# The first attention of a four-layer kernel, rebuilt: scores made once with queries on partitions, shares divided on GpSimd and turned by TensorE

## The chip, the cores and the metric

One NeuronCore of a Trainium2 chip runs the whole program in one launch. The metric is its time on the device in microseconds, the median of several executions. A profile of one execution gives the spans quoted below.

## What is computed

The program is a chain of eight blocks on x of 2 x 1024 x 128 numbers in fp32: four attention-like blocks, each followed by a feed-forward block. The change is in the first one, which the reference has as follows (two batches, 1024 tokens, 16 heads of 64, exact GELU):

```
q, k, v = xn @ Wq, xn @ Wk, xn @ Wv            # by head; q times 1/8
attn = softmax(where(causal, q @ k.T, -max))    # b, 16, 1024, 1024
out = attn @ v
adj = clip(attn + eye, 0, 1)
deg = sum(adj, -1)
feats = v
for l in range(2):
    h = feats @ gnn_w[l] + gnn_b[l]
    feats = gelu(adj @ h / deg + feats)
out = out + feats @ lin_w + lin_b
return layer_norm(out.concat_heads @ Wo, gamma_out)
```

Since every row of attn sums to 1, the diagonal of adj is 1 and deg is 2 minus the row's own share.

## The kernel before

Function l0_attention works unit by unit: a unit is one pair of heads of one batch, 8 for each batch, 16 in all. Each engine has its own instruction queue, written out by hand in first(), body(g, prev, nb), tail() and last(), and semaphores tie them together. While body(g) finishes unit g, it also starts unit u = g + 1 and does the last part (GELU, turning F, mixing) of the unit before. The order within each queue is fixed by the code.

Scores are made with keys on partitions (score, L628): E holds the exponentials of the lower triangle of tiles, by key tile jt, as the aggregation (aggregate, L643) wants them. A softmax needs the maximum of each query's row, though, so the scores are made a first time with queries on partitions (row_part, L576, and its mask, L580), VectorE takes maxima (row_max, L867 to L873, widened at L879), TensorE turns them to lie along the free side (max_rows, L610, copied by ScalarE at L456) and subtracts them from the second scores by one more matmul pass (L633). The scores have three passes, of high and low halves of Q and K in a reduced fp32 form (QH, QL, KH, KL); both heads of the pair use half of the array's rows each.

VectorE caps the block on the diagonal (L887) and takes the diagonal's values (L892). ScalarE exponentiates a piece for both heads in one instruction (L486). The exponentials aren't divided: GpSimd adds them over key tiles (L384), TensorE sums them over partitions (row_sums, L673 to L679) and turns the sums (turn_sums, L687), VectorE makes factors (sums, L908 to L913), takes reciprocals of all sums (inverse, L925), writes the diagonal for the second aggregation (set_own, L931), and GpSimd multiplies the aggregated values by the reciprocals (quotient, L356) and adds the last part (L365). project (L558) and values (L569) multiply in full fp32. product (L695) and mix (L731) apply the small weights, turn_f (L723) transposes F. GpSimd also does the sums for the own token (L389, L392), biases (L350, L400) and out2 (L371). Two PSUM banks `ring` hold projections and scores, two banks `agg` the two halves of an aggregation, `turn` and `prod` are for turned tiles and products.

## Time and profile before

| | us |
|---|---|
| median of three runs | 1900.37 (1896.89 to 1900.47) |
| the profiled execution | 1896.2 |
| its span | 1894.4 |
| the first attention, from its first matmul to its last addition | 31.99 to 1002.3 |
| one unit in the loop | 56.0 |

The page of the profile gives the busy time of each engine over the whole span; other views give it for stretches, by line, by kind of instruction and by wait. PE is TensorE, PEld its loading of weights, DVE is VectorE, ACT is ScalarE, POOL is GpSimd. Waits of an engine that has nothing pressing to do cost nothing, so a wait is to be read together with what the other engines do meanwhile.

### The profile page before, as it was taken

To read this page: it belongs to the slowest core of one execution; us is meant where nothing else is said; L and a number is where in the kernel's file an instruction comes from. 1 tells how busy PE (TensorE), PEld (TensorE's weight loads), DVE (VectorE), ACT (ScalarE), POOL (GpSimd) and SP (SyncE) were. 2 spreads that over 40 slices of the span, in tenths; PEclk is the share of its full clock that TensorE was granted. 3 is DMA by queue.
4 is the path that set the end of the run, shared out by engine and by line. 5 is a ranking of instruction groups with operands and counts; after the bars stand their busy time and mean duration, and the time that the engine had idled before them with its cause. 6 is when DMAs were issued, how large, how long until landed. Compare 5 with 4: busy or idle time off the path is not lost. (4 is left out here: it accounts for less than half of the span.)

```text
span 1894.4 us, 25517 instructions
## 1 busy us (share of the span) xinstructions
PE 1505.1 (79%) x8265; PEld 885.8 (47%) x8265; DVE 1289.5 (68%) x2925; ACT 767.1 (40%) x1180; POOL 857.2 (45%) x564
## 2 busy tenths in 40 slices
PE   3999999999989999999984786955239466667776
PEld 2545555545654555555462454634227322222466
DVE  5477776677747777667738653668653489999744
ACT  1344545444444454544434531322102175545234
POOL 0355565666445656656640010000024209999445
PEclk9799999999999999999987885977559677989868
DMA  1000000000000000000000000000701212222112
GB/s 56 1 7 6 6 6 6 6 0 6 7 2 6 6 6 6 6 6 0 1 1 13 7 1 6 17 14 3 222 14 31 66 44 89 99 84 94 47 47 85
DMA packets 42461, 53.41 MB, mean 28 GB/s; under 512 B 8529, under 2 KB 29930, under 8 KB 42130
## 3 DMA queue, kind: packets, MB, share of 16 engines
q1 hardware_dynamic: 39634, 46.84, 8.0%
q0 software_dynamic: 2752, 5.65, 1.2%
q8 instruction: 38, 0.62, 0.1%
q14 instruction: 37, 0.30, 0.1%
HBM read 42.82 MB, written 9.26 MB: 27 GB/s over the span
## 5 line engine op out<-in xcount | busy, mean ns | idle before, releaser
L486 ACT ACTIVATE l0a_E<-l0a_ring 128x1024 f32<-128x1024 f32 x192 | 150.3, 810 | 187.4 <-DVE l0a_scrap L892 180.4
L384 POOL TENSOR_TENSOR l0a_acc<-l0a_acc,l0a_E 128x1536 f32<-128x1536 f32 (+2 forms) x96 | 200.9, 2093 | 10.4 <-ACT l0a_E L486 1.5
L2791 PE MATMUL mx_ysum<-mx_hst,main_ident 128*128 128x512 f32 x256 | 135.2, 663 | 40.7 <-POOL mx_hst L2910 33.0
L2925 POOL TENSOR_TENSOR mx_dBu<-mx_XI,mx_BB 128x1024 f32<-128x1024 f32 x64 | 139.5, 2208 | 50.0 <-DVE mx_DT L2965 50.0
L643 PE MATMUL l0a_agg<-l0a_E,l0a_VH 128*64 128x512 f32 (+3 forms) x768 | 152.7, 505 | 0.1
L643 PE MATMUL l0a_agg<-l0a_E,l0a_F 128*64 128x512 f32 (+3 forms) x768 | 150.0, 508 | 0.0
L887 DVE TENSOR_TENSOR l0a_ring<-l0a_ring,l0a_cap 128x256 f32<-128x256 f32 x128 | 55.0, 430 | 110.1 <-PE l0a_ring L633 110.1
L2894 ACT ACTIVATE mx_dA<-mx_DT,mx_A 128x512 f32<-128x512 f32 x128 | 88.2, 690 | 96.1 <-DVE mx_hst L3013 96.1
L925 DVE RECIPROCAL l0a_AT<-l0a_RB 128x128 f32<-128x128 f32 x128 | 111.9, 920 | 1.5
L2791 PEld LDWEIGHTS mx_ysum<-mx_hst,main_ident 128*128 128x128 f32 x256 | 51.7, 209 | 107.2 <-issue 51.3
L384 POOL TENSOR_TENSOR l0a_acc<-l0a_E 128x1792 f32<-128x1792 f32 x16 | 64.4, 4027 | 81.1 <-ACT l0a_E L486 81.1
L165 PE MATMUL n_turned<-main_ident,n_xn 128*128 128x128 f32 x96 | 25.9, 456 | 92.0 <-DVE n_xn L135 92.0
L628 PE MATMUL l0a_ring<-l0a_QH,l0a_KH 64*128 64x512 f32 (+3 forms) x384 | 81.4, 420 | 18.8 <-ACT l0a_E L486 17.0
L576 PE MATMUL l0a_ring<-l0a_KH,l0a_QH 64*128 64x512 f32 (+3 forms) x384 | 80.6, 440 | 18.6 <-DVE l0a_mxb L873 5.5
L628 PEld LDWEIGHTS l0a_ring<-l0a_QH,l0a_KH 64*128 64x128 f32 x384 | 36.6, 187 | 109.7 <-ACT l0a_E L486 66.1
L371 POOL TENSOR_TENSOR l0a_S<-l0a_S,l0a_F1B 128x512 f32<-128x512 f32 x32 | 40.9, 1277 | 101.2 <-DVE l0a_S L917 101.2
L3013 DVE TENSOR_TENSOR_SCAN mx_hst<-mx_dA,mx_hst,mx_dBu 128x512 f32<-128x512 f32 x64 | 81.9, 1279 | 3.6
L389 POOL TENSOR_TENSOR l0a_T<-l0a_VW,l0a_small 128x512 f32<-128x512 f32 x32 | 33.3, 1042 | 110.5 <-DVE l0a_small L913 110.5
L576 PEld LDWEIGHTS l0a_ring<-l0a_KH,l0a_QH 64*128 64x128 f32 x384 | 35.4, 187 | 100.9 <-DVE l0a_mx L871 32.3
L871 DVE TENSOR_REDUCE l0a_mx<-l0a_ring 128x2 fp32r<-128x1024 f32 x64 | 78.1, 1220 | 5.4 <-PE l0a_ring L576 5.4
L892 DVE SCALAR_TENSOR_TENSOR l0a_scrap<-l0a_ring,main_ident 128x128 f32<-128x128 f32 x256 | 74.5, 291 | 8.9
L3013 DVE TENSOR_TENSOR_SCAN mx_hst<-mx_dA,mx_dBu 128x512 f32<-128x512 f32 x64 | 76.8, 1199 | 2.7 <-PE mx_ysum L2791 2.7
(520 smaller groups left out, 3731.6 us busy)
## 6 DMA issues: line engine op xcount, KB each, us to landing
mx_BB<-mx_brows SPq DMA_DIRECT2D x32, 512.0 KB, 3.6
l0a_wp<-in_wqkv SPq DMA_DIRECT2D x16, 192.0 KB
moe_rows<-moe_XR SPq DMA_DIRECT2D x2, 1032.0 KB
moe_Wg<-in_f_wg SPq DMA_DIRECT2D x8, 256.0 KB, 5.6
moe_Wu<-in_f_wu SPq DMA_DIRECT2D x8, 256.0 KB, 5.8
moe_Wd<-in_f_wd SPq DMA_DIRECT2D x8, 256.0 KB, 5.8
moe_Y<-rt_zeros SPq DMA_DIRECT2D x2, 1024.0 KB, 11.1
e_back<-moe_Y SPq DMA_DIRECT2D x8, 256.0 KB, 4.9
```

The costliest lines, as they stand in the source:

```text
L384: pool.tensor_tensor(dst, src, E[:, :, ecol[jt]:ecol[jt] + w], ALU.add).then_inc(acc_done, 1)
L486: act.activation(E[:, :, at:at + n], pair(k % 2)[:, :, 0:n], ACT.Exp).then_inc(exp_done, 1)
L576: mm = pe.matmul(pair(r)[:, h, 0:c1 - c0], QH[hi(h), it * P:(it + 1) * P], KH[hi(h), c0:c1], start=True, stop=c1 <= it * P)
L628: pe.matmul(out[:, h, 0:n], a[hi(h), keys], b[hi(h), at], start=a is KH and b is QH, stop=False, skip_group_check=True)
L643: mm = pe.matmul(agg[c][cols, lo - 512 * c:512], feats[:, jt, cols], E[:, h, at + lo:at + hi], start=(jt == 0), stop=(jt == 4 * c + 3), sk ...
L871: dve.tensor_reduce(mx[:, :, it], pair(0)[:, :, :], AX_X, ALU.max).then_inc(max_done, 1)
L892: dve.scalar_tensor_tensor(scrap[:, :], pair(k % 2)[:, h, 0:P], 1.0, ident[:, :], ALU.mult, ALU.mult, accum_out=eii[:, jt, h:h + 1]).then_ ...
L925: dve.reciprocal(AT[:, t], RB[:, t]).then_inc(inv_done, 1)
L2791: mm = pe.matmul(ysum[h][:, c * 512:(c + 1) * 512], ident[:, :], hst[:, k % DEEP, c * 512:(c + 1) * 512], start=(n == 0), stop=(n == NS - ...
L2894: act.activation(dA[:, c * 512:(c + 1) * 512], DT[:, h, b * SEQ + c * 512:b * SEQ + (c + 1) * 512], ACT.Exp, scale=A[:, h, n:n + 1]).then_ ...
L2925: pool.tensor_tensor(dBu[:, k % DEEP, :], du_of(h, b), BB[:, q % 3, :], ALU.mult).then_inc(dBu_ready, 1)
L3013: dve.tensor_tensor_scan(hst[:, k % DEEP, half], dA[:, half], dBu[:, k % DEEP, half], hst[:, k % DEEP, 511:512] if c else 0.0, ALU.mult, A ...
```

## The change

The scores are made once, with queries on partitions, in the same three passes, and the causal mask is added to the same bank. VectorE takes the negated row maximum out of PSUM (row_low), ScalarE uses it as the bias of the exponential and lets it sum its results (exps, one instruction for each head), VectorE takes the reciprocals (row_share), GpSimd multiplies the rows of A by them (shares), TensorE transposes the tiles (turn) and ScalarE and VectorE copy them in turns into E (turn_out). So E holds finished shares; the sums over key tiles, over partitions and the quotient go. The own share is read from E's diagonal (own_share), the factors follow from it (own_factors), and a predicated copy writes 1 there (set_own). project and values multiply high and low halves, three passes for each product, of XH, XL, WH and WL, which are made on ScalarE and GpSimd; XL and XH once for all tokens ahead of the first unit (`pe.wait_ge(x_lo, 2)`). `agg` is one bank now for both halves, and two banks `tr` take turned tiles. first() of each queue now does all of scores(0), and a body ends with the scores of the next unit; SP loads the next weights once w_lo and comp_ready are there. The pieces are by query tile: one for tiles 0 to 3, two for tiles 4 to 7, 12 in all; the turned groups are of two tiles, 20 in all, the even ones copied by ScalarE. The diff, cut to its core (GpSimd and ScalarE, then TensorE, then VectorE):

```diff
+            def shares(u, it):
+                pool.wait_ge(share_done, u * ST + (it + 1))
+                w = (it + 1) * P
+                a = A[:, it % 3, :, 0:w]
+                pool.tensor_tensor(a, a, spread(share[:, it, :], [P, 2, w]), ALU.mult).then_inc(shared, 1)
...
+                pool.wait_ge(small_ready, g * 2 + (c + 1))
+                pool.wait_ge(vw_kept, g * 2 + (c + 1))
+                pool.wait_ge(vb_done, g * 2 + (c + 1))
...
             def body(g, prev, nb):
...
-                    pool.wait_ge(t1a_done, g * 2 + (c + 1))
-                    pool.tensor_tensor(heads8(T, c), heads8(T, c), VB[:, 4 * c:4 * c + 4, :].rearrange("p a (h w) -> p (a h) w", w=DH),
-                                       ALU.add).then_inc(t1_done, 1)
-                pool.wait_ge(own_set, g * 16 + 16)
+                u = g + 1
...
+                    weights_lo(u)
+                own_part(g, 0)
+                own_part(g, 1)
+                if nb is not None:
+                    shares(u, 0)
...
+                first_bias(g, 0)
+                if nb is not None:
...
+                first_bias(g, 1)
+                if nb is not None:
...
+                    keep_vb(u, 0)
+                    keep_vb(u, 1)
+                    shares(u, 4)
+                    shares(u, 5)
...
-                for c in range(2):
...
-                    t = slice(4 * c, 4 * c + 4)
-                    pool.tensor_tensor(F1B[:, t, :], *add_bias(F1[:, t, :], 1), ALU.add).then_inc(f1b_done, 1)
...
-                    pool.wait_ge(t1_done, g * 2 + 2)
-                    keep_vb(g + 1)
+                    shares(u, 6)
+                if prev is not None:
+                    out_sum(g, prev, 1)
                 out2(g, 0)
+                if nb is not None:
+                    shares(u, 7)
...
+            def exps(u, k):
+                it, c0 = pieces[k]
+                act.wait_ge(low_done, u * ST + (it + 1))
+                if c0 == 0:
+                    wait(act, turned, u * NG + through[it - 3] if it >= 3 else u * NG - (NG - through[it + 6 if it < 2 else 5]))
+                n = piece_end(k) - c0
+                sums = total_b[:, it - 4, :] if c0 else total[:, it, :]
+                for h in range(2):
+                    act.activation(A[:, it % 3, h, c0:c0 + n], pair(k % 2)[:, h, 0:n], ACT.Exp, bias=low[:, it, h:h + 1],
+                                   accum_out=sums[:, h:h + 1]).then_inc(exp_done, 1)
+
+            def turn_out(u, n):
+                act.wait_ge(turned, u * NG + (n + 1))
+                dst, src = turned_to(n)
+                act.activation(dst, src, ACT.Copy).then_inc(turned_act, 1)
...
+            def scores(u, g, prev):
...
+                if more:
+                    act.activation(spare[:, :], one[:, 0:1], ACT.Exp)
+                    exps(u, 0)
+                    exps(u, 1)
+                    turn_out(u, 0)
+                    exps(u, 2)
+                    exps(u, 3)
+                if second:
+                    keep_u2(g, 0)
+                if more:
+                    turn_out(u, 2)
+                    exps(u, 4)
+                    exps(u, 5)
+                    turn_out(u, 4)
+                if second:
+                    keep_u2(g, 1)
+                if more:
+                    exps(u, 6)
+                    exps(u, 7)
+                if third:
+                    keep_ft(g, 0)
+                    keep_ft(g, 1)
+                if more:
+                    turn_out(u, 6)
+                    exps(u, 8)
+                    exps(u, 9)
+                if third:
+                    keep_gl(g, 0)
+                if more:
+                    turn_out(u, 8)
+                if third:
+                    keep_gl(g, 1)
+                if more:
+                    turn_out(u, 10)
+                    exps(u, 10)
+                    exps(u, 11)
+                    turn_out(u, 12)
+                    turn_out(u, 14)
+                if second:
+                    keep_ua(g)
+
```

```diff
+                cols = slice(part * P, (part + 1) * P)
+                if part == 0:
+                    pe.wait_ge(w_lo, u + 1)
...
+                    at = slice(b * SEQ + c * 512, b * SEQ + (c + 1) * 512)
+                    pe.matmul(half(dst, c), WH[:, cols], XH[:, at], start=True, stop=False)
+                    pe.matmul(half(dst, c), WH[:, cols], XL[:, at], start=False, stop=False)
+                    mm = pe.matmul(half(dst, c), WL[:, cols], XH[:, at], start=False, stop=True)
...
+            def score(u, *ks):
...
+                for k in ks:
+                    it, c0 = pieces[k]
+                    c1 = piece_end(k)
+                    if k < 2:
+                        pe.wait_ge(vw_kept, u * 2 + (k + 1))
+                    else:
+                        pe.wait_ge(exp_done, u * NEXP + 2 * (k - 1))
+                    out = pair(k % 2)
+                    for a, b in ((QH, KH), (QH, KL), (QL, KH)):
+                        for h in range(2):
+                            mm = pe.matmul(out[:, h, 0:c1 - c0], a[hi(h), it * P:(it + 1) * P], b[hi(h), c0:c1],
+                                           start=a is QH and b is KH, stop=a is QL and c1 <= it * P, skip_group_check=True)
+                    if c1 > it * P:
+                        for h in range(2):
+                            mm = pe.matmul(out[:, h, it * P - c0:c1 - c0], identb[:, :], mask[:, :], start=False, stop=True,
+                                           skip_group_check=True)
+                    mm.then_inc(score_ready, 1)
...
+            def turn(u, *ns):
+
+                for n in ns:
+                    it, jt = groups[n]
+                    pe.wait_ge(shared, u * ST + (it + 1))
+                    wait(pe, turned_dve if n % 2 else turned_act, u * NK + (n // 2))
...
+                        for t in range(jt, min(jt + 2, it + 1)):
+                            at = (2 * h + t - jt) * P
+                            mm = pe.transpose(tr[n % 2][:, at:at + P], A[:, it % 3, h, t * P:(t + 1) * P], ident[:, :])
+                    mm.then_inc(turned, 1)
...
+            def attend(g, c):
...
+                wait_turned(pe, g, through[4 * c + 3])
+                if c == 0:
+                    wait(pe, u2_kept, g * 2)
                 else:
...
+                    pe.wait_ge(ut_kept, g * 2 + 1)
+                for jt in range(4 * c + 4):
+                    mm = aggregate(VH, jt, c)
...
+            def second(g, c, *tiles):
...
+                for jt in tiles:
+                    if jt == 0:
+                        if c == 0:
+                            pe.wait_ge(ut_kept, g * 2 + 2)
+                            pe.wait_ge(gelu1_done, g * 2 + 1)
+                            pe.wait_ge(own_set, g * ST + 4)
+                        else:
+                            pe.wait_ge(u2_kept, g * 2 + 1)
+                    if jt == 4:
+                        pe.wait_ge(gelu1_done, g * 2 + 2)
+                        pe.wait_ge(own_set, (g + 1) * ST)
+                    mm = aggregate(F1, jt, c)
...
+            def scores(u, g, prev):
...
+                more, two, three = u is not None, g is not None, prev is not None
+                if more:
+                    score(u, 0, 1)
+                if two:
+                    second(g, 0, *range(4))
+                if more:
+                    score(u, 2)
+                    turn(u, 0)
+                    score(u, 3)
+                    turn(u, 1)
+                if two:
+                    second(g, 1, 0, 1, 2)
+                if more:
+                    score(u, 4, 5)
+                    turn(u, 2, 3)
+                if two:
+                    second(g, 1, 3, 4, 5)
+                if more:
+                    turn(u, 4, 5)
+                    score(u, 6)
+                if two:
+                    second(g, 1, 6, 7)
+                if more:
+                    score(u, 7)
+                if three:
+                    for c in range(2):
+                        turn_f(g, c, u * NK + 3 if more else g * NK + NK)
+                if more:
+                    if three:
+                        pe.wait_ge(ft_kept, g * 2)
+                    turn(u, 6, 7)
+                    score(u, 8)
+                if three:
+                    pe.wait_ge(s1a_done, g * 2 + 2)
+                    mix(g, 0)
+                if more:
+                    turn(u, 8)
+                    score(u, 9)
+                if three:
+                    mix(g, 1)
+                if more:
+                    turn(u, 9, 10)
+                    score(u, 10)
+                if two:
+                    product2(g, prev, 0)
+                if more:
+                    turn(u, 11)
+                    score(u, 11)
+                if two:
+                    product2(g, prev, 1)
+                if more:
+                    turn(u, 12, 13, 14, 15)
...
             def body(g, prev, nb):
...
+                u, more = g + 1, nb is not None
+                if prev is None:
+                    wait(pe, ft_kept, g * 2)
+                if more:
+                    pe.wait_ge(turned_act, g * NK + 8)
+                    composite(u)
+                attend(g, 0)
+                if more:
+                    pe.wait_ge(comp_hi, u + 1)
+                    pe.wait_ge(comp_lo, u + 1)
+                turn(g, 16, 17)
+                if more:
+                    pe.wait_ge(exp_done, g * NEXP + (NEXP - 2))
+                    if prev is None:
+                        wait(pe, y_kept, 2 * (g // PAIRS))
+                    project(u, ring[0], 0, nb, q_ready)
+                turn(g, 18, 19)
+                if more:
+                    pe.wait_ge(exp_done, (g + 1) * NEXP)
+                    project(u, ring[1], 1, nb, k_ready)
                 product1(g, 0)
-                turn_sums(g)
-                if nb is not None:
-                    values(u, nb)
-                if prev is not None:
-                    pe.wait_ge(s_read, g + 1)
-                    turn_f(g, 0)
-                if nb is not None:
-                    row_scores(u, 0)
+                attend(g, 1)
+                if more:
+                    values(u, nb, 0)
                 product1(g, 1)
```

```diff
+            def row_share(u, it):
+                dve.wait_ge(exp_done, u * NEXP + done_at[it])
+                if it >= 4:
+                    step = Count(dve_step, u * UNIT + (it - 4))
+                    step.then_wait(dve, dve.tensor_tensor(total[:, it, :], total[:, it, :], total_b[:, it - 4, :], ALU.add))
+                dve.reciprocal(share[:, it, :], total[:, it, :]).then_inc(share_done, 1)
...
+            def own_share(g, c):
+                for it in range(4 * c, 4 * c + 4):
+                    wait_turned(dve, g, through[it])
+                    for h in range(2):
+                        wait(dve, own_done, g * 2 * ST + 2 * it + h - 1)
+                        dve.scalar_tensor_tensor(scrap[:, h, :], E[:, h, ecol[it]:ecol[it] + P], 1.0, ident[:, :], ALU.mult, ALU.mult,
+                                                 accum_out=own[:, it, h:h + 1]).then_inc(own_done, 1)
...
+            def own_factors(g, c):
...
+                dve.wait_ge(own_done, g * 2 * ST + (8 * c + 8))
+                wait(dve, s2a_done, g * 2)
+                step.then_wait(dve, dve.tensor_scalar(small[:, 1, s], a, -1.0, 2.0, ALU.mult, ALU.add))
+                step.then_wait(dve, dve.reciprocal(small[:, 0, s], small[:, 1, s]))
+                dve.tensor_scalar(small[:, 2, s], small[:, 0, s], -1.0, 1.0, ALU.mult, ALU.add).then_inc(small_ready, 1)
...
-            def set_own(g):
...
-                        dve.scalar_tensor_tensor(e_tile(h, jt, jt), ident[:, :], small[:, 2, k:k + 1], e_tile(h, jt, jt),
...
+            def set_own(g, c):
+                for jt in range(4 * c, 4 * c + 4):
+                    tile = E[:, :, ecol[jt]:ecol[jt] + P]
+                    dve.copy_predicated(tile, ident[:, :].bitcast(I32).unsqueeze(1).broadcast_to([P, 2, P]),
+                                        spread(one[:, 0:2], [P, 2, P])).then_inc(own_set, 1)
...
             def out1(g, c):
+                scaled(S, g, c, p1_ready, s1a_done)
                 dve.wait_ge(s1a_done, g * 2 + (c + 1))
                 dve.wait_ge(t1_done, g * 2 + (c + 1))
                 dve.tensor_tensor(heads8(S, c), heads8(S, c), heads8(T, c), ALU.add).then_inc(s1_done, 1)
...
+            def scores(u, g):
...
+                if more:
+                    row_low(u, 0, 1)
+                    row_share(u, 0)
+                    row_low(u, 2)
+                    row_share(u, 1)
+                    row_low(u, 3)
+                    turn_out(u, 1)
+                    row_share(u, 2)
+                    row_low(u, 4)
+                    row_share(u, 3)
+                    row_low(u, 5)
+                    turn_out(u, 3)
+                    turn_out(u, 5)
+                    row_low(u, 6)
+                    row_share(u, 4)
+                    row_low(u, 7)
+                    turn_out(u, 7)
+                    row_low(u, 8)
+                    row_share(u, 5)
+                    row_low(u, 9)
+                    turn_out(u, 9)
+                    row_low(u, 10)
+                    row_share(u, 6)
+                if second:
+                    out2(g, 0)
+                if more:
+                    row_low(u, 11)
+                    turn_out(u, 11)
+                    row_share(u, 7)
+                if second:
+                    out2(g, 1)
+                if more:
+                    turn_out(u, 13)
+                    turn_out(u, 15)
...
+                u, more = g + 1, nb is not None
+                if more:
+                    composite_lo(u)
+                own_share(g, 0)
+                own_factors(g, 0)
+                turn_out(g, 17)
                 if more:
                     keep_q_lo(u)
+                turn_out(g, 19)
+                if more:
                     keep_k_lo(u)
...
                 out1(g, 0)
...
-                scaled(S, g, 1, p1_ready, s1a_done)
+                set_own(g, 0)
+                own_share(g, 1)
+                own_factors(g, 1)
                 out1(g, 1)
...
+                set_own(g, 1)
+                scores(u if more else None, g)
```

## Rows read from the trace of the kernel before

**Rows 1.** The page, part 1: busy us of each engine (share of the span) and instructions.

```profile
PE 1505.1 (79%) x8265; PEld 885.8 (47%) x8265; DVE 1289.5 (68%) x2925; ACT 767.1 (40%) x1180; POOL 857.2 (45%) x564
```

**Rows 2.** Windows view, one unit (busy us and instructions, clock); then VectorE's timeline.

```profile
370.70:426.70 56.00, 54.05 (x339) 29.62 (x339) 40.75 (x94) 27.19 (x44) 33.99 (x21) 1.00 0.02 5
...
370.70 0.17 DVE L908 COPY l0a_small<-l0a_turn 128x16 f32<-128x16 f32 x1 [1.72 <-PE l0a_turn L687]
...
426.66 0.17 DVE L908 COPY l0a_small<-l0a_turn 128x16 f32<-128x16 f32 x1 [1.72 <-PE l0a_turn L687]
```

**Rows 3.** Waits over four units: waiter <- releaser: us in total, times, longest us.

```profile
ACT l0a_E L486 <- DVE l0a_scrap L892: 43.7, 28, 2.2
POOL l0a_T L389 <- DVE l0a_small L913: 28.0, 4, 7.0
...
PEld l0a_ring L628 <- ACT l0a_E L486: 15.0, 16, 1.3
```

**Rows 4.** Timeline, TensorE and one ScalarE row: start us, us, engine line op, names, count.

```profile
423.79 1.16 PE L695 MATMUL l0a_prod<-l0a_gnn_lin,l0a_UT 128*128 128x128 f32 x8
...
424.78 1.84 PE L687 MATMUL l0a_turn<-l0a_pick,l0a_RB 128*128 128x2 f32 x16
...
426.49 3.70 PE L569 MATMUL l0a_ring<-l0a_wp,main_xnT 128*128 128x256 f32 x16
...
430.02 0.60 PE L723 MATMUL l0a_turn<-main_ident,l0a_S 128*128 128x128 f32 x4
...
439.89 0.28 PE L580 MATMUL l0a_ring<-l0a_mask,l0a_identb 128*128 128x128 bf16 x2
...
440.10 1.08 PE L643 MATMUL l0a_agg<-l0a_E,l0a_F 128*64 128x512 f32 x4
...
454.55 0.50 PE L628 MATMUL l0a_ring<-l0a_QH,l0a_KH 64*128 64x512 f32 x2
...
455.34 0.40 PE L633 MATMUL l0a_ring<-l0a_top,l0a_part 64*128 64x512 f32 x2
...
455.78 1.03 ACT L486 ACTIVATE l0a_E<-l0a_ring 128x1024 f32<-128x1024 f32 x1 [0.50 <-PE l0a_ring L633]
```

**Rows 5.** VectorE's groups by form, the 16 units: count | busy us, mean ns | idle before.

```profile
L925 DVE RECIPROCAL l0a_AT<-l0a_RB 128x128 f32<-128x128 f32 x128 | 111.9, 920 | 1.5
L892 DVE SCALAR_TENSOR_TENSOR l0a_scrap<-l0a_ring,main_ident 128x128 f32<-128x128 f32 x254 | 74.0, 291 | 8.8
L871 DVE TENSOR_REDUCE l0a_mx<-l0a_ring 128x2 fp32r<-128x1024 f32 x60 | 73.2, 1220 | 5.2 <-PE l0a_ring L576 5.2
L931 DVE SCALAR_TENSOR_TENSOR l0a_E<-main_ident,l0a_small,l0a_E 128x128 f32<-128x128 f32 x256 | 68.6, 345 | 0.0
...
L892 DVE DVE_READ_ACCUMULATOR l0a_scrap<-l0a_ring,main_ident 128x1 f32 x254 | 20.9, 82 | 0.0
```

**Rows 6.** ScalarE's groups by form, the same stretch and columns.

```profile
L486 ACT ACTIVATE l0a_E<-l0a_ring 128x1024 f32<-128x1024 f32 x96 | 98.1, 1024 | 133.3 <-DVE l0a_scrap L892 126.2 <-PE l0a_ring L633 7.0
...
L429 ACT ACTIVATE l0a_T<-l0a_prod,l0a_linb 128x512 f32<-128x512 f32 x32 | 22.1, 691 | 12.1 <-PE l0a_prod L731 12.1
...
L443 ACT ACTIVATE l0a_U<-l0a_agg 128x512 f32<-128x512 f32 x32 | 19.1, 598 | 101.4 <-PE l0a_agg L643 101.4
...
L486 ACT ACTIVATE l0a_E<-l0a_ring 128x256 f32<-128x256 f32 x32 | 12.2, 382 | 18.7 <-DVE l0a_scrap L892 18.7
```

**Rows 7.** GpSimd's groups by form, the same stretch and columns.

```profile
L384 POOL TENSOR_TENSOR l0a_acc<-l0a_E 128x1792 f32<-128x1792 f32 x16 | 64.4, 4027 | 81.1 <-ACT l0a_E L486 81.1
...
L389 POOL TENSOR_TENSOR l0a_T<-l0a_VW,l0a_small 128x512 f32<-128x512 f32 x32 | 33.3, 1042 | 110.5 <-DVE l0a_small L913 110.5
```

**Rows 8.** Windows view of the start of the attention: busy us (x) by engine, then clock.

```profile
42.70:47.20 4.50, 3.00 (x19) 1.39 (x18) 3.00 (x4) 1.09 (x2) 1.27 (x1) 1.00 0.19 58
47.20:55.50 8.30, 6.40 (x26) 3.46 (x26) 7.96 (x12) 0.63 (x1) 0.00 (x0) 0.51 0.00 0
...
61.00:68.00 7.00, 6.31 (x24) 3.24 (x24) 1.03 (x5) 3.27 (x4) 1.19 (x1) 0.51 0.00 0
```

648 lines of the change are left out of this document (222 added, 426 removed).

## The prediction

> **What bounds the kernel now.** I first read the page's engine totals [rows 1]: TensorE (PE) is busy 79% of the span, over stages that the change doesn't touch too. So I went to one head pair (a unit) of the first attention. The copy at L908 recurs every 55.96 us, and in that unit the windows view has PE busy 54.05 us, VectorE (DVE) 40.75, ScalarE (ACT) 27.19, GpSimd (POOL) 33.99, at a granted clock of 1.00 [rows 2]. The waits over four units [rows 3] say the same from the other side: the weight loads of the scores wait for exponentials 3.8 us a unit, while ACT waits 10.9 us and POOL 7.0 us for others. PE sets the pace, and its queue is so ordered that almost every wait of another engine lies beside other PE work. Busy time of pipelined matmuls overstates the work. By spacing I get, for one unit [rows 4]: a pass of a 512-column score piece 0.23 us (the fourth begins 0.79 us after the first, with 0.11 us of lead); 4,608 columns a pass give 1.92 us, four passes 7.7 and the row scores 1.9; 16 masks 1.7; the two aggregations 7.7 each (a column is four passes' worth: 0.86 us for 512); values 3.7, projections 3.4, products 3.9, mixes 1.7, transposes of F 0.5 x 2, row sums 1.7 (1,024 columns at the same rate), turned sums 1.85, turned maxima 1.05 (eight at the spacing of L723, rounded up), composite 0.25. Sum 45 us; the other 11 are short waits and the start of each run of matmuls.
>
> **The change, part by part, for one unit.** PE loses the second making of the scores (1.9 us), the maxima's pass (1.9), the turning of the maxima (1.05), row sums (1.7) and turned sums (1.85), and has projections and values in three fast passes for four slow ones (about 0.8 us each less: 12 matmuls of 0.22 for 3.4 us, 24 of 0.12 for 3.7). That is 10.0 us less. It gains 72 transposes at 0.12 us, the spacing of the four at L723 [rows 4]: 8.6 us. Net -1.4 us: nearly nothing, against the 9,216 extra elements that other engines must carry out of PSUM.
> DVE [rows 5]: gone are 8 caps, 16 diagonals out of the scores, 8 reciprocals of 0.92 and 16 STT of 0.35 (about 23 us with small steps). Added are ten copies out of the turned banks (5.5 us), 16 diagonals out of E at 0.37 with their accumulator read, shares and small factors (5) and eight predicated copies of 256 elements. No row shows a predicated copy; the ends are 0.17 (a 16-element step took 0.17, L908 in [rows 2]) and 0.69 (twice L931), and I take 0.43, between. The sum is 38 for 40.75: less.
> ACT [rows 6]: one exponential for both heads (1.02 at 1,024) becomes two with a bias per partition. From 1,024 and 256 elements the slope is 0.836 ns and the start 0.17 us; a bias column adds 0.09 (L429 against L443); and the accumulator of ACT is in no row: its bounds are 0 and 0.22 us, my value 0.08 to 0.10, that of DVE's read [rows 5]. So a piece of 512 costs 1.45 us where it cost 1.02, one of 128 costs 0.8. Ten copies out of the turned banks add 4.9 us. ACT goes from 27 to about 38 us: not a bound by itself.
> POOL [rows 7]: the sums of exponentials (21 us) go and so does the quotient's first half (2.5); shares times A come: 9,216 elements at 2.0 to 2.25 ns (L389 broadcasts one operand, L384 does not) is 18.7 to 20.7 us, and the low weights about 0.9. 34 becomes about 36 us. The last share, 2,048 elements, takes 4.1 to 4.6 us in one piece; I take 4.5.
> By totals every engine is under 46 us, so only the order can cost. Weight DMAs on SP's queue wait for w_lo and comp_ready for vw_ready and so start earlier, with a unit to land in: nothing. At the start, XH (1.0 us) and two halves of XL on POOL (2.3 each) stand before the first projection: +5 us once.
>
> **The chain.** What is new is that PE can't run ahead: for each query tile the order is PE scores, DVE row maximum, ACT two exponentials, PE next scores in the same ring bank, and from tile 4 on both banks must be reduced before the first exponential. I walked one unit in each queue's written order, t = 0 at score(u,0); durations as above, reductions 1.22 us for 1,024 elements [rows 5], a hand-over 0.05 (L633 ends at 455.74, ACT begins at 455.78) to 0.1 [rows 4].
> (a) DVE arrives from set_own at 3.7, reduces, the exponentials of piece 0 begin at 4.2, and score 2 at 5.05.
> (b) Score 3 is done at 7.75. PE has second(g,1) next, which since there is one agg bank waits for keep_u2(g,0), and that stands on ACT behind the exponentials of piece 3: PE waits 9.2 to 10.95. Scores 4 and 5 stand behind it: ready at 15.3. Exponentials of tile 4 start at 16.9.
> (c) Score 6 waits behind second(g,1,3..5) and two turns, so tile 5's exponentials start at 23.15. PE, after turn_f, waits for keep_ft, which ACT does after them: 23.0 to 26.6. Score 8 is behind that wait; tile 6 starts at 31.95.
> (d) mix(g,1) waits for keep_gl(g,0), behind tile 6's exponentials: PE idle 30.6 to 35.3, with turns 9, 10 and score 10 behind. Tile 7's exponentials: 42.25 to 45.1.
> (e) POOL has shares(6), out_sum and out2 before shares(7), which ends at 50.9; out2(g,1) and the low weights follow, to 53.1, and project(Q) waits for them. PE idles some 2.3 + 2.3 + 1.2 us.
> (f) Turns, both projections, product, the second half of attend (5.5 us), values, product, values: 67.4, the next t = 0. DVE's chain of KL, out1, set_own, own_share, own_factors, POOL's own_part (2.5 us in its way), out1, set_own ends 3.8 us later, which is (a) again.
> So 67.4 us where it is 56.0, of which PE works 44 to 45 and idles 22. PE's busy share, now 54.05 of 56, falls to about two thirds.
>
> **The clock.** The start of this attention shows what such gaps do [rows 8]: from 42.7 to 47.2 PE was busy 3.0 of 4.5 us at 1.00 (2.4 GHz), and then the clock was 0.51 (1.2 GHz) from 47.2 to 68, even while PE was busy 6.3 of 7.0 us. Steps (c) to (e) have gaps of 3 to 5 us. If all of the chain's PE steps behind them ran at half speed, about 8 us of them would double: 0 to +8 us a unit; I take +2, as some gaps are covered by a recovered stretch (attend, 5.5 us without a break). The Trainium skill, "TensorE: Matmul & The Clock Gate", section on HAM oscillation, warns in the same sense that idle gaps between bursts bring the clock back down; by that alone the upper part of this range would be the likelier.
> Another rule speaks against the change: POOL does elementwise work of two inputs at about half of VectorE's speed ("GPSIMD Engine Reference", 4.1 Engine selection, of the Trainium skill). By it the shares belong on DVE: the last would take about 2.5 us, and 2 us of step (e) would go, but DVE would have some 10 us more.
>
> **The sum.** 67.4 + 2 - 56.0 = 13.4 us a unit, 16 units (the first unit's scores and the last one's second half stand alone, about what the row maxima's start and the last unit do now): 214 us, + 5 at the start, on the execution's own 1896.2 us (1894.4 span and 1.8 around): 2115 us. The runs' median, 1900.4, is 4 us above it, inside my error.
>
> **Rivals.** (1) Faster, by one mechanism: the queues' waits are covered, and the unit follows PE's work, as it does now. For it: each engine's sum falls or stays below 46 us, and today's unit hides nearly all such waits. Against it: (b), (c) and (d) are waits of PE itself on an ACT instruction queued behind exponentials of scores that PE must make just before. It decides if these three cost under 1 us together; then 53 us a unit, 1896 - 48 + 5 = 1853 us. Chance 0.09. (2) Same mechanism as mine with shorter steps (no accumulator cost, 2.0 ns on POOL, half of the waits covered): 59 to 62 us a unit, 1950 to 1997 us. 0.16. (3) The clock stays at 1.2 GHz for most of a unit: 73 to 76 us a unit, 2175 to 2220 us. 0.18. (4) It doesn't do what it says or both effects cancel: within 0.2%, 0.02. My case, 2000 to 2170 us, has 0.55.
> The range must leave out no more than 2 in 10: 1960 to 2200 leaves out (1), (4), a little of (2) and under half of (3). Faster 0.09, same 0.02, slower 0.89; 0.2%, 4 us, is about what a measurement of this kernel can tell from no change.
>
> **What would show it.** In the profile after: a period of 65 to 72 us; PE's waits headed by ft/gl/u2 copies of ACT (lines of mix, turn_f, second) and by the exponentials; PE busy near two thirds of a unit and clock clearly under 1.00 in slices 3 to 21; POOL busy over half with its longest piece near 4.5 us; exponential pieces of 512 near 0.69 us each. It is wrong if PE's waits for keep_gl, keep_ft and keep_u2 are each under 0.5 us, or if the period is under 60.

## The result, and the profile after

The changed kernel takes 2178.22 us (median of 8 runs, 2174.80 to 2181.37) against 1900.14 us for the kernel before in the same rounds: 1.146 times as long, 95% interval 1.145 to 1.148. The forecast was 2115 us in a range of 1960 to 2200. The profiled execution of the changed kernel spans 2175.7 us (before 1894.4) at a mean granted clock of 0.823 (before 0.883).

The page of the changed kernel, part 1, then the clock row of part 2 [rows 1]:

```profile
PE 1551.8 (71%) x8265; PEld 972.2 (45%) x8265; DVE 1268.9 (58%) x2921; ACT 888.4 (41%) x1838; POOL 836.5 (38%) x564
...
PEclk9788988888898898898888878759665876899958
```

No engine's share of the span grew by more than a point (ScalarE, 40% to 41%), and yet the kernel is 278 us longer. That points to order, and not to work. The table load of the second gelu (L515) recurs once a unit, at 167.34 and 614.93 us and, in the second batch, at 781.79 and 1225.83: twelve units of 74.3 us on average, where L908 recurred every 55.96 [rows 2]. The single periods lie between 72.4 and 76.5 us, and the unit followed here, of 76.46 us, is one of the longest. It runs from the first row score at 397.74 to the next at 474.20, and is cut where PE's waits lie. The windows view; columns: stretch, its length, busy us (instructions) of PE, PEld, DVE, ACT, POOL, clock, DMA share, GB/s:

```profile
397.74:407.60 9.86, 6.85 (x55) 3.88 (x54) 5.64 (x13) 8.21 (x23) 3.63 (x4) 0.96 0.00 0
407.60:414.00 6.40, 6.31 (x18) 2.10 (x20) 0.00 (x0) 0.04 (x1) 1.94 (x2) 0.53 0.00 0
414.00:427.70 13.70, 8.36 (x67) 5.01 (x64) 8.04 (x11) 7.16 (x21) 6.68 (x4) 0.98 0.00 0
427.70:434.80 7.10, 7.02 (x26) 4.13 (x26) 2.15 (x4) 0.60 (x1) 1.89 (x1) 0.55 0.00 0
434.80:444.50 9.70, 5.19 (x17) 3.07 (x16) 1.81 (x3) 4.71 (x12) 2.12 (x2) 0.65 0.00 0
444.50:452.70 8.20, 4.94 (x38) 3.73 (x36) 5.17 (x10) 3.26 (x9) 5.64 (x4) 0.91 0.00 0
452.70:459.00 6.30, 6.12 (x25) 2.99 (x25) 4.37 (x11) 2.22 (x6) 5.82 (x3) 0.58 0.00 0
459.00:474.20 15.20, 15.20 (x102) 10.87 (x100) 11.33 (x44) 8.45 (x12) 4.66 (x4) 1.00 0.07 17
397.74:474.20 76.46, 60.00 (x339) 35.77 (x338) 38.51 (x94) 34.64 (x83) 32.37 (x21) 0.82 0.01 3
```

The last row answers to the first of [rows 2]: PE busy 60.00 of 76.46 us where it was 54.05 of 56.00, and the others all below 40. PE idles 16.5 us a unit, and four stretches, each right behind one of its waits, run at 0.53 to 0.65, near the lower level (1.2 GHz). PE's waits in the timeline of the same unit; columns: start, us, engine, line, operation, names, count [idle before <- releaser]:

```profile
407.69 5.39 PE L691 MATMUL l0a_agg<-l0a_E,l0a_F 128*64 128x512 f32 x12 [1.72 <-ACT l0a_U L506]
...
415.34 2.58 PE L691 MATMUL l0a_agg<-l0a_E,l0a_F 128*64 128x512 f32 x12
417.85 1.09 PE L682 MATMUL l0a_tr<-main_ident,l0a_A 128*128 128x128 f32 x8
...
427.78 1.94 PE L682 MATMUL l0a_tr<-main_ident,l0a_A 128*128 128x128 f32 x8 [5.18 <-ACT l0a_FT L519]
...
439.36 2.08 PE L763 MATMUL l0a_prod<-l0a_FT,l0a_gnn_lin 128*128 128x512 f32 x2 [4.51 <-ACT l0a_T L523]
...
449.52 1.26 PE L682 MATMUL l0a_tr<-main_ident,l0a_A 128*128 128x128 f32 x8 [1.34 <-POOL l0a_A L372]
452.76 1.84 PE L682 MATMUL l0a_tr<-main_ident,l0a_A 128*128 128x128 f32 x6 [1.98 <-ACT l0a_E L491]
...
455.38 3.65 PE L691 MATMUL l0a_agg<-l0a_E,l0a_VH 128*64 128x512 f32 x16
458.95 1.09 PE L682 MATMUL l0a_tr<-main_ident,l0a_A 128*128 128x128 f32 x8
...
484.14 2.79 PE L691 MATMUL l0a_agg<-l0a_E,l0a_F 128*64 128x512 f32 x12 [1.72 <-ACT l0a_U L506]
```

The releasers are the three copies of steps (b), (c) and (d): keep_u2 (L506), keep_ft (L519), keep_gl (L523). Twelve matmuls of L691 take 5.39 us behind a wait and 2.58 without one, eight transposes 1.94 and 1.09. A wait does not always do this, though: the last line shows the next unit, where the same twelve matmuls behind the same wait of 1.72 us take 2.79. Of the fifteen waits of 1.72 us in this trace, nine are followed by about 2.8 us, two by 4.49 and four by 5.39. Behind the waits of 4.9 to 5.2 us for L519 the eight transposes take 1.94 or 1.97 us each time. What those copies stand behind is in ScalarE's timeline and, before it, VectorE's and GpSimd's; one fence of one unit, same columns:

```profile
415.50 0.41 DVE L921 TENSOR_REDUCE l0a_low_part<-l0a_ring 128x2 f32<-128x256 f32 x1
415.94 1.63 DVE L924 TENSOR_TENSOR l0a_low<-l0a_low_part 128x2 f32<-128x2 f32 x1
...
422.48 1.62 DVE L924 TENSOR_TENSOR l0a_low<-l0a_low_part 128x2 f32<-128x2 f32 x1
...
435.88 0.16 DVE L924 TENSOR_TENSOR l0a_low<-l0a_low_part 128x2 f32<-128x2 f32 x1
...
448.53 0.87 DVE L924 TENSOR_TENSOR l0a_low<-l0a_low_part 128x2 f32<-128x2 f32 x1
...
415.67 1.89 POOL L372 TENSOR_TENSOR l0a_A<-l0a_A,l0a_share 128x1024 f32<-128x1024 f32 x1 [6.13 <-DVE l0a_share L932]
...
421.76 2.32 POOL L372 TENSOR_TENSOR l0a_A<-l0a_A,l0a_share 128x1280 f32<-128x1280 f32 x1 [1.74 <-DVE l0a_share L932]
...
446.21 3.17 POOL L372 TENSOR_TENSOR l0a_A<-l0a_A,l0a_share 128x1792 f32<-128x1792 f32 x1 [5.39 <-DVE l0a_share L932]
...
452.69 3.60 POOL L372 TENSOR_TENSOR l0a_A<-l0a_A,l0a_share 128x2048 f32<-128x2048 f32 x1 [0.85 <-DVE l0a_share L932]
...
417.69 0.69 ACT L485 ACTIVATE l0a_A<-l0a_ring,l0a_low 128x512 f32<-128x512 f32 x1 [1.86 <-DVE l0a_low L924]
...
424.21 0.69 ACT L485 ACTIVATE l0a_A<-l0a_ring,l0a_low 128x512 f32<-128x512 f32 x1 [2.62 <-DVE l0a_low L924]
...
426.45 1.09 ACT L519 ACTIVATE l0a_FT<-l0a_tr 128x512 f32<-128x512 f32 x2
```

Two things stand here. PE had turned F by 422.6, but keep_ft runs at 426.45, behind tile 5's exponentials, which began at 424.21. And the minimum of two elements (L924), a small step that the forecast does not name, takes 1.63 us: it ends at 417.57, within 0.01 us of GpSimd's multiplication of 1,024 elements (415.67 + 1.89 = 417.56). The ones at 422.48 and 448.53 end within 0.02 us of GpSimd's (424.10 and 424.08, 449.40 and 449.38). At 435.88, with GpSimd free, it takes 0.16.

The groups by form over the first attention (60 to 1260 us); columns: count | busy us, mean ns | idle before. They answer to [rows 5 to 7]:

```profile
L485 ACT ACTIVATE l0a_A<-l0a_ring,l0a_low 128x512 f32<-128x512 f32 x188 | 127.1, 683 | 263.6 <-DVE l0a_low L924 259.0 <-DVE l0a_low L918 4.6
L485 ACT ACTIVATION_READ_ACCUMULATOR l0a_A<-l0a_ring,l0a_low 128x1 f32 x372 | 75.0, 202 | 0.0
...
L924 DVE TENSOR_TENSOR l0a_low<-l0a_low_part 128x2 f32<-128x2 f32 x63 | 74.4, 1181 | 2.2
L965 DVE COPY_PREDICATED l0a_E<-main_ident,l0a_one 128x256 f32<-128x256 int32 x128 | 47.4, 450 | 0.0
...
L372 POOL TENSOR_TENSOR l0a_A<-l0a_A,l0a_share 128x2048 f32<-128x2048 f32 x16 | 57.6, 3600 | 21.0 <-DVE l0a_share L932 21.0
```

### The profile page after: what moved, and what is told of

Its sections match the earlier page's. It is cut to its first block and busy times, and to the rows that moved or that the text cites. A ratio compares the mean times of both kernels' runs of the same rounds, so it can differ in the third digit from the quotient of the medians.

```text
span 2175.7 us, 26848 instructions
## 1 busy us (share of the span) xinstructions
PE 1551.8 (71%) x8265; PEld 972.2 (45%) x8265; DVE 1268.9 (58%) x2921; ACT 888.4 (41%) x1838; POOL 836.5 (38%) x564
## 5 line engine op out<-in xcount | busy, mean ns | idle before, releaser
L372 POOL TENSOR_TENSOR l0a_A<-l0a_A,l0a_share 128x256 f32<-128x256 f32 (+7 forms) x128 | 269.6, 2106 | 441.1 <-DVE l0a_share L932 441.1
L682 PE MATMUL l0a_tr<-main_ident,l0a_A 128*128 128x128 f32 x1152 | 208.0, 323 | 171.2 <-ACT l0a_FT L519 67.1
L485 ACT ACTIVATE l0a_A<-l0a_ring,l0a_low 128x512 f32<-128x512 f32 (+3 forms) x384 | 217.6, 577 | 271.1 <-DVE l0a_low L924 259.0
L682 PEld LDWEIGHTS l0a_tr<-main_ident,l0a_A 128*128 128x128 f32 x1152 | 157.5, 167 | 237.9 <-issue 162.6
L921 DVE TENSOR_REDUCE l0a_low_part<-l0a_ring 128x2 f32<-128x1024 f32 (+3 forms) x128 | 130.6, 1022 | 170.6 <-PE l0a_ring L665 137.3
L937 DVE COPY l0a_E<-l0a_tr 128x512 f32<-128x512 f32 (+1 forms) x160 | 101.3, 633 | 203.3 <-PE l0a_tr L682 203.3
L691 PE MATMUL l0a_agg<-l0a_E,l0a_F 128*64 128x512 f32 (+3 forms) x768 | 151.3, 533 | 26.5 <-ACT l0a_U L506 26.5
L691 PE MATMUL l0a_agg<-l0a_E,l0a_VH 128*64 128x512 f32 (+3 forms) x768 | 154.5, 559 | 0.0
L491 ACT ACTIVATE l0a_E<-l0a_tr 128x512 f32<-128x512 f32 (+1 forms) x160 | 89.2, 558 | 158.3 <-PE l0a_tr L682 158.3
L763 PE MATMUL l0a_prod<-l0a_FT,l0a_gnn_lin 128*128 128x512 f32 x64 | 57.3, 992 | 62.7 <-ACT l0a_T L523 62.4
L691 PEld LDWEIGHTS l0a_agg<-l0a_E,l0a_VH 128*64 128x64 f32 x768 | 59.2, 156 | 92.5 <-issue 86.2
L691 PEld LDWEIGHTS l0a_agg<-l0a_E,l0a_F 128*64 128x64 f32 x768 | 52.1, 143 | 103.7 <-issue 67.0
L944 DVE SCALAR_TENSOR_TENSOR l0a_scrap<-l0a_E,main_ident 128x128 f32<-128x128 f32 x256 | 85.5, 396 | 0.2 <-DVE l0a_scrap L944 0.2
```

What stands on the lines that cost most here:

```text
L372: pool.tensor_tensor(a, a, spread(share[:, it, :], [P, 2, w]), ALU.mult).then_inc(shared, 1)
L485: act.activation(A[:, it % 3, h, c0:c0 + n], pair(k % 2)[:, h, 0:n], ACT.Exp, bias=low[:, it, h:h + 1], accum_out=sums[:, h:h + 1]).then_i ...
L491: act.activation(dst, src, ACT.Copy).then_inc(turned_act, 1)
L682: mm = pe.transpose(tr[n % 2][:, at:at + P], A[:, it % 3, h, t * P:(t + 1) * P], ident[:, :])
L691: mm = pe.matmul(agg[cols, lo - 512 * c:512], feats[:, jt, cols], E[:, h, at + lo:at + top], start=(jt == 0), stop=(jt == 4 * c + 3), skip ...
L921: dve.tensor_reduce(low_part[:, r, it - 4, :], src, AX_X, ALU.max, negate=True).then_inc(low_part_done, 1)
```

## The experiments

My theory: PE waits for copies that ScalarE has queued behind exponentials, the exponentials wait for row maxima, these for scores that PE makes only after its wait, and the clock falls behind each wait. Rivals: the copies' waits are only where a longer chain shows; the granted clock alone is the cost; GpSimd's division is the cost. All edits are to the changed kernel (2178 us), all in the first attention. "Clock" and waits are from the windows and waits views of 180 to 480 us (four to five units), where the changed kernel has 0.86 and PE waits 20.7 us for L519 and 18.8 for L523.

**Clock held up by unread matmuls.**

```diff
+            def fill(n, bank):
...
+                for _ in range(n):
+                    pe.matmul(bank[:, :], XH[:, 0:P], XH[:, 0:512], start=True, stop=True, skip_group_check=True)
...
+                if more and three:
+                    pe.wait_ge(s1a_done, g * 2 + 2)
+                    fill(6, prod)
                 if two:
                     second(g, 1, 0, 1, 2)
...
                     if three:
+                        fill(14, prod)
                         pe.wait_ge(ft_kept, g * 2)
...
+                if more and three:
+                    pe.wait_ge(u2_kept, g * 2 + 2)
+                    fill(18, agg)
                 if three:
                     mix(g, 1)
...
-                    turn(u, 12, 13, 14, 15)
+                    if three:
+                        fill(4, agg)
+                    turn(u, 12, 13)
+                    if three:
+                        fill(4, agg)
+                    turn(u, 14, 15)
```

> The changed kernel with extra one-pass matmuls of 512 columns, whose results nobody reads, put ahead of TensorE's four known waits in a unit: 6 before second(g,1), 14 before the wait for keep_ft, 18 before mix(g,1), 8 around the last turns. Work is only added (46 matmuls, 10 us a unit at 2.4 GHz). If the low clock behind the gaps (0.53, 0.55, 0.58 in the trace of the changed kernel) is what makes the unit 75 us and not 67, the clock stays near 1.00 in the unit and the unit falls to 68 to 70 us: 2070 to 2100 us. If only the order of the queues and the steps of other engines count, the time stays at 2178 or grows by what sticks out of the waits, up to 5 us a unit: 2178 to 2260 us.

Measured 2114.0 us (1.113, interval 1.111 to 1.116), a unit of about 69.3 us and a clock of 0.98. With 46 more matmuls in PE's queue a unit the kernel is 64 us faster, 4.0 us a unit. That is 14 us above the theory's 2100 and far under the rival's 2178. Since work and two waits of PE were only added, the gain can only be the clock's: it is a real part, at least a quarter of the 278 us that the change costs, and not the whole.

**The shares of tiles 3 to 6 later on VectorE.**

```diff
                     row_low(u, 4)
-                    row_share(u, 3)
                     row_low(u, 5)
+                    row_share(u, 3)
...
                     row_low(u, 6)
-                    row_share(u, 4)
                     row_low(u, 7)
+                    row_share(u, 4)
```

Shares 5 and 6 move likewise, behind row_low(u,9) and row_low(u,11).

> The changed kernel with the order of VectorE's queue changed in scores(): row_share(3) to row_share(6) now come behind the second row_low of the next tile, so that GpSimd's multiplication isn't under way when VectorE takes the minimum of two values (L924, 1.18 us on average where an undisturbed one took 0.16). If that minimum waits for GpSimd's instruction because both use the same way to memory, L924 falls to about 0.2 us and the unit by 3 to 4.5 us (three such waits on the chain): 2105 to 2130 us. If the long minimum is covered, or the later shares cost as much, the time stays within 10 us of 2178.

Measured 2166.1 us (1.141, 1.139 to 1.144), between the two expectations. The minimum fell to 0.16 us, as expected, but the time by only 12 us: PE now waited 21.7 us for GpSimd's shares, where it had waited 9.0. Its wait for L519 fell from 5.2 to 3.7 us at the longest. So the collision is real and avoidable, and the first way of avoiding it pays for it elsewhere.

**The copies of F's transposes first.**

```diff
-                if more:
-                    exps(u, 6)
-                    exps(u, 7)
                 if third:
                     keep_ft(g, 0)
                     keep_ft(g, 1)
                 if more:
+                    exps(u, 6)
+                    exps(u, 7)
                     turn_out(u, 6)
```

> The changed kernel with one move: ScalarE copies the turned F (keep_ft, 1.1 us for both) before the exponentials of tile 5 and not behind them. Order theory: TensorE's wait before turn(6,7), 5.2 us, falls to under 1.5 us; the exponentials of tile 5 start up to 1 us later; the unit gets 2.5 to 4 us shorter: 2115 to 2140 us. Rival (the chain through maxima and exponentials is as long whatever TensorE's order): the wait moves to score(8), behind exponentials 6, and the unit changes by under 1 us: 2165 to 2190 us.

Measured 2101.5 us (1.108, 1.105 to 1.110): 77 us gone by moving two copies ahead of four exponentials, more than I had expected at best. The clock rose to 0.91 by itself, and of the waits for copies those for L523 (5.5 us at the longest) and L506 (1.7) remained. Part of the 77 us is the clock's: the waits of 1.72 us for L506 are now followed by full rate in fourteen of fifteen cases, where it had been nine.

**The first copy of the mix first.**

```diff
                     turn_out(u, 6)
-                    exps(u, 8)
-                    exps(u, 9)
                 if third:
                     keep_gl(g, 0)
                 if more:
+                    exps(u, 8)
+                    exps(u, 9)
                     turn_out(u, 8)
```

> The changed kernel with one move: ScalarE's keep_gl(g,0) before the exponentials of tile 6 and not behind them. Order theory: TensorE's wait of 4.5 to 5 us before mix(g,1) goes, turns 9 and 10 run beside the exponentials, and score 10 starts when its bank is free; the unit gets 3 to 5 us shorter (a gap less, so some clock too): 2100 to 2130 us. Rival (steps of ScalarE and VectorE bound the tile anyway): under 1 us a unit, 2165 to 2190 us.

Measured 2139.7 us (1.127, 1.125 to 1.130), 39 us gone, a little short of what was expected; the wait for L519 stayed at 20.7 us.

**All three copies first:** the two moves above, and

```diff
                     exps(u, 2)
-                    exps(u, 3)
                 if second:
                     keep_u2(g, 0)
                 if more:
+                    exps(u, 3)
                     turn_out(u, 2)
```

> On ScalarE, keep_u2(g,0) moves ahead of exps(u,3), keep_ft ahead of exps(u,6) and (u,7), keep_gl(g,0) ahead of exps(u,8) and (u,9): all three waits of my steps (b), (c), (d) in one kernel. Alone, the second took 77 us off the changed kernel (4.8 a unit) and the third 39 (2.4). In both runs one of the other two waits stayed (the one for keep_gl at 5.5 us longest, the one for keep_ft at 5.2). Theory of the walk: the three are in series on PE, so the gains add or do better, since the clock drops come with the gaps: a unit of 62 to 66 us, 1970 to 2040 us, and a granted clock in the loop of 0.95 or more. Rival: the row scores are the true chain and PE's waits for the exponentials (L491) take the place of the copies' waits: a unit no shorter than 68, 2080 to 2110 us.

Measured 2047.2 us (1.079, 1.076 to 1.081), a unit of about 65.1 us and a clock of 0.91. PE's timeline of one unit, same columns as above (L681 and L762 here are L682 and L763 of the changed kernel):

```profile
390.17 1.09 PE L681 MATMUL l0a_tr<-main_ident,l0a_A 128*128 128x128 f32 x8 [1.53 <-POOL l0a_A L372]
...
392.63 1.13 PE L762 MATMUL l0a_prod<-l0a_FT,l0a_gnn_lin 128*128 128x512 f32 x2
...
397.12 0.65 PE L681 MATMUL l0a_tr<-main_ident,l0a_A 128*128 128x128 f32 x4 [1.29 <-POOL l0a_A L372]
400.09 0.66 PE L681 MATMUL l0a_tr<-main_ident,l0a_A 128*128 128x128 f32 x4 [2.32 <-ACT l0a_E L491]
```

None of the three copies heads a wait any more, and 131 us are gone, where the two single moves add up to 115. That the copies' place is a cause is thus shown for keep_ft and keep_gl alone and for all three together; keep_u2 was moved only with the others, so the 16 us above the sum can be its part or come of the three together. But the unit came out at the upper end of the 62 to 66 expected and the kernel 7 us above the 2040, with a clock below the 0.95: what waits now (shares, and copies out of the turned banks) still costs PE gaps of 1 to 2.3 us.

**Only the shares of tiles 3 and 4 later:** of the diff above that moves them, the two places shown, without shares 5 and 6; alone, and with the three copies first.

> Only the two shares row_share(3) and row_share(4) of VectorE move behind the second row minimum of the next tile, so that the two-element minimum of that tile's row maximum no longer meets GpSimd's multiplication. With four shares moved, the kernel took 12 us less than the changed one while PE waited 12.7 us more for GpSimd's shares (21.7 against 9.0 us in four units). Theory: the gain of the shorter minimum (1.4 us on the chain at tiles 4 and 5, twice a unit) is kept, and the later shares cost nothing at these two tiles: 2.0 to 3.0 us a unit, 2130 to 2146 us. Rival: the late shares of tiles 3 and 4 are what cost, and the result is that of the four: 2160 to 2180 us.

Alone: 2147.2 us (1.132, 1.129 to 1.134), 31 us gone, 1 us above the first theory's 2146. PE's wait for L519 is 3.7 us at the longest here too.

> The order of ScalarE's queue and the two later shares of VectorE together. If the chain is DVE's row maximum, exponentials, next score throughout, both gains add: 2 to 3 us a unit under the kernel with the order alone, about 1930 to 2000 us. If with PE's waits gone the maxima are reached with time to spare, or the shares become the late term, it is within 10 us of the kernel with the order alone, or slower.

Together: 2079.7 us (1.097, 1.094 to 1.099), 32 us slower than the order alone. The same edit gains 31 in one order and loses 32 in the other. This is the second expectation (the shares become the late term) in its "or slower", by more than its 10 us. PE's timeline at the place that answers to the fence above, in two units:

```profile
265.89 1.09 PE L681 MATMUL l0a_tr<-main_ident,l0a_A 128*128 128x128 f32 x8 [2.80 <-POOL l0a_A L372]
...
276.88 0.66 PE L681 MATMUL l0a_tr<-main_ident,l0a_A 128*128 128x128 f32 x4 [3.54 <-ACT l0a_E L491]
...
466.13 1.97 PE L681 MATMUL l0a_tr<-main_ident,l0a_A 128*128 128x128 f32 x8 [2.80 <-POOL l0a_A L372]
...
469.61 2.07 PE L762 MATMUL l0a_prod<-l0a_FT,l0a_gnn_lin 128*128 128x512 f32 x2
...
478.30 0.66 PE L681 MATMUL l0a_tr<-main_ident,l0a_A 128*128 128x128 f32 x4 [3.54 <-ACT l0a_E L491]
```

Turn 6 needs tile 4's shares. They come later by the edit, and PE waits 2.79 or 2.80 us for them in twelve units, where it waited 1.53 to 1.55. In three of the twelve the transposes behind the wait take 1.97 us and the mix 2.07, as in the lower fence; in the other nine the transposes take 1.09, as in the upper one. From the start of turn 6 to turn 10 it is 9.4 to 12.2 us, on average 10.6, where the copies-first kernel has 9.92 in each of its twelve. So 1.26 us of longer wait and 0.7 us behind it make 2.0 us a unit, which is the 32 us; the clock's drop is a smaller part of it than the wait. In the changed kernel's own order PE stands at this place waiting for keep_ft anyway (L519), which is why, as I read it, the later shares cost nothing there.

**Nearly no division.**

```diff
-                w = (it + 1) * P
+                w = 8
                 a = A[:, it % 3, :, 0:w]
```

> GpSimd multiplies only the first 8 columns of each row block of the shares (16 elements for up to 2,048 a tile), so the division of all other columns is left out of this kernel; all its waits and signals stay. It takes about 17 us of GpSimd's work off a unit, the 3.6 us of the last share off the path, and with it what the two-element minimum of VectorE waits for GpSimd. Theory (the division's own duration is one term of step (e), 3.6 us, plus 1.4 at each of three minima, 7.8 us a unit in all): 2040 to 2065 us, with the minimum (L924) back at 0.16 to 0.25 us. Rival: PE's waits for ScalarE's copies carry the unit, and they only grow by what the rest loses: 2120 to 2178 us.

Measured 2115.2 us (1.115, 1.113 to 1.117): 63 us, about 3.9 us a unit, half of what I gave the theory and 5 us under the rival's lower end: between the two. This kernel leaves out the division, which its result needs; it only prices it. PE still waits 18.7 us for L519 (3.7 each, for 5.2) and 18.0 for L523 (4.5 at the longest). The minimum's mean is 0.49 us. So with nearly all of GpSimd's division gone the copies' waits are still the largest. But the division, by its length and by what it does to the minimum, costs 63 us, about what the unread matmuls gave back; the two overlap, since the clock rose to 0.89 here.

**The division on VectorE,** in the changed order and behind the three copies.

```diff
                 dve.reciprocal(share[:, it, :], total[:, it, :]).then_inc(share_done, 1)
+                if it >= 0:
+                    dve.wait_ge(share_done, u * ST + (it + 1))
+                    for h in range(2):
+                        a = A[:, it % 3, h, 0:(it + 1) * P]
+                        mul = dve.tensor_scalar(a, a, share[:, it, h:h + 1], None, ALU.mult)
+                    mul.then_inc(shared, 1)
```

GpSimd's shares() returns at once. It also waits now for `ot_kept` at the end of each body and of the tail.

> The division of the shares is undone from GpSimd alone: VectorE multiplies each head's rows by that head's share (a scalar per partition) right behind the reciprocal, 16 multiplications a unit; GpSimd does none. By L1108 of the kernel before (512 elements in 0.43 us, L135 128 in 0.34) the slope is about 0.25 to 0.7 ns an element, so the last tile costs 1.0 to 1.7 us for 3.6, and the sum on VectorE is 5 to 9 us a unit. Leaving nearly all of the division out had taken 63 us (3.9 a unit) off the changed kernel. Theory (the division and its collision with the minimum are on the chain, and VectorE has room): most of these 63 come back, 2115 to 2150 us, with L924 under 0.3 us. Rival: VectorE's multiplications now stand ahead of its row maxima, which carry the chain: 2165 to 2220 us.

> ScalarE's order with the three copies first (2047 us alone, about 65 us a unit) and the division on VectorE as in the run beside it. With that order PE waits 42.9 us in 300 for transposes' shares and banks (L681 for GpSimd 19.2, for ScalarE's copies out of the turned banks 21.5), some 4 and 4.5 us a unit. Theory: the waits for GpSimd go and part of what stands behind them: 3 to 5 us a unit under the order alone, 1965 to 2000 us. Rival: with VectorE at 46 us or more of a unit of 62, its row maxima and its copies out of the turned banks come later by as much: 2030 to 2070 us. Faster than the kernel before it is by neither.

Measured 2204.7 us (1.161, 1.159 to 1.163), and 2064.5 us (1.087, 1.085 to 1.089) with the copies first: 26 and 17 us slower than with GpSimd, both in the rival's range. VectorE's groups in the first of them, 180 to 480 us:

```profile
L942 DVE TENSOR_SCALAR l0a_A<-l0a_A,l0a_share 128x1024 f32<-128x1024 f32 x8 | 5.7, 750 | 0.1
...
L942 DVE TENSOR_SCALAR l0a_A<-l0a_A,l0a_share 128x128 f32<-128x128 f32 x8 | 4.6, 616 | 0.1
...
L929 DVE TENSOR_TENSOR l0a_low<-l0a_low_part 128x2 f32<-128x2 f32 x16 | 2.7, 170 | 0.5
```

The last tile is divided in 1.5 us for 3.6 and the minimum is back at 0.17, and still the kernel loses, although leaving the division out had gained 63 us. What it gains at these places it pays for elsewhere: the multiplications now stand in VectorE's queue ahead of its row maxima and its copies. PE's wait for keep_u2, behind tile 3's exponentials, grew from 1.72 to 2.6 or 2.7 us, and the twelve matmuls behind it take 4.3 to 4.5 us in all fifteen units. Its waits for VectorE's copies out of the turned banks grew from 1.6 to 9.6 us in 300.

**The division on VectorE, copies first, and 24 unread matmuls:** the diff of the first experiment with other counts.

```diff
-                    fill(6, prod)
+                    fill(4, prod)
...
-                        fill(14, prod)
+                        fill(6, prod)
...
-                    fill(18, agg)
+                    fill(6, agg)
```

> The kernel of the run beside it with 24 unread matmuls of 512 columns in PE's queue ahead of four of its waits (4, 6, 6 and 8, some 5 us of PE work a unit at full clock). With the changed kernel's order 46 of them brought the granted clock from 0.86 to 0.98 and took 64 us off. Theory (what is left above PE's own work is in part the clock, 0.91 with the order alone): 1 to 3 us a unit under its neighbour, and a clock of 0.95 or more. Rival: the waits that they covered are gone, so they only lengthen PE's queue: 0 to 3 us a unit above its neighbour.

Measured 2046.6 us (1.078, 1.076 to 1.080), 18 us under its neighbour at a clock of 0.96: the theory. It is level with the copies first alone (2047.2).

**The mixture:** copies first, 24 unread matmuls, and VectorE divides tile 7 only.

```diff
+                if it >= 7:
+                    dve.wait_ge(share_done, u * ST + (it + 1))
+                    for h in range(2):
+                        a = A[:, it % 3, h, 0:(it + 1) * P]
+                        mul = dve.tensor_scalar(a, a, share[:, it, h:h + 1], None, ALU.mult)
+                    mul.then_inc(shared_last, 1)
```

PE waits for `shared_last` before tile 7's turns, GpSimd leaves shares(7) out and has the same wait for `ot_kept`.

> What the runs so far point to, in one kernel: ScalarE's order with the three copies first (2047 us alone), GpSimd dividing the shares of tiles 0 to 6, VectorE those of tile 7 alone (two multiplications of 0.75 us where GpSimd takes 3.6), and the 24 unread matmuls of the fourth kernel of this order (they took 18 us off their neighbour and brought the clock from 0.91 to 0.96). Theory (the pieces add, since the last division has nothing of VectorE's behind it that PE waits for): 34 us for the last share and 10 to 20 for the clock, 1990 to 2010 us. Rival: the turned banks' copies end step (e) instead of the share, and the clock's part alone is left: 2025 to 2045 us. By neither is it faster than the kernel before.

Measured 2057.1 us (1.083, 1.081 to 1.085): 10 us slower than the copies first alone, outside both expectations, with the clock at 0.98 and a unit of 64.9 us. Each was measured against the kernel before in its own rounds, and the two intervals just touch at 1.081, so only "not faster" is firm. At nearly full clock and without the 3.6 us share the unit is no shorter, but this doesn't clear either of the two, since the edits also cost: counted from the dummy exponential that loads the table (`spare`) in the units of that window, tile 4's maximum comes 0.9 us later than with the copies first alone (13.1 for 12.2), with 4 unread matmuls ahead of it; from there to tile 7's it is 22.8 us for 23.8 to 25.2; and from there to the next unit 28.8 to 29.1 for 28.2 to 29.0, with 8 unread matmuls and VectorE's division in it. No run has the copies first with unread matmuls or with tile 7's division alone. The waits view of this kernel, 180 to 480 us (waiter <- releaser: us, times, longest):

```profile
ACT l0a_A L491 <- DVE l0a_low L946: 52.9, 20, 5.1
DVE l0a_low_part L943 <- PE l0a_ring L670: 41.3, 20, 3.8
...
PE l0a_tr L687 <- ACT l0a_E L497: 16.8, 10, 2.3
```

Exponentials wait for maxima and maxima for scores, with PE waiting for the copies out of the turned banks: the chain itself. That this is what sets the remaining 65 us is read from the waits; no run took it away. No version here comes near the kernel before; the best two are at 1.078 and 1.079. So of the 278 us the moved copies explain 131, and of the larger part that is left, 9 us a unit, the experiments show little: some 18 us are the clock's, going by the unread matmuls in this order, and the rest is argued.

## Why the prediction held, and where its steps were wrong

Direction and range were right, and so was the mechanism as far as it was tested: PE waits for three copies queued behind exponentials. The time was not my case's, though. My case ended at 2170 us and 2178 lies 8 above it, where only rival (3) had put anything. The likeliest time was 63 us short: 69.4 us a unit forecast, 74.3 measured. That would be 78 us over 16 units, and luck hid part of it: the sum took 16 full units, where 16 times 18.3 and the later start would be 297 us, but the attention grew by only 275 (its last addition ended at 1002.3 and ends at 1277.6). The start itself was right: the first projection came 4.5 us later (32.55, 37.03), 5 forecast. The walk, which holds no clock term, against the unit shown, which is 2 us longer than the mean:

| stretch | forecast us | measured us |
|---|---|---|
| score 0 to tile 4's exponentials | 16.9 | 19.95 |
| to tile 5's | 6.25 | 6.5 |
| to tile 6's | 8.8 | 11.95 |
| to tile 7's | 10.3 | 13.3 |
| to project(Q) | 10.85 | 10.36 |
| to the next score 0 | 14.3 | 14.4 |

- **The waits** (b), (c), (d) were forecast at 1.75, 3.6 and 4.7 us and are 1.72, 5.18 and 4.51. The excess of (c) is the minimum's: keep_ft stands behind tile 5's exponentials, these behind a minimum of 1.62 us, and in the two kernels with later shares, where this minimum took 0.16, the wait was 3.7. That they are waits of ScalarE's queue order is shown by the moves (131 us). Rival (1), that they would be covered, is out.
- **The clock was the mis-sized term.** I took +2 us out of 0 to +8. In the unit shown the operations behind the waits take twice their time: 5.39 for 2.79, 1.94 for 1.09, and the mix 2.08 where the copies-first kernel has it at 1.13. These are on PE's path to the next score: from turn 6 to the end of score 9 it is 7.07 us where the copies-first kernel has 4.75, and such stretches make most of the 3 us excess of each of the three long rows. The unread matmuls gave back 4.0 us a unit, net of their own time, so the term is 4 at least. The Trainium skill, "TensorE: Matmul & The Clock Gate", on HAM oscillation, says that idle gaps of TensorE bring the clock down again. The trace agrees for the gaps of 4.5 to 5.2 us, which were followed by the lower rate each time; a gap of 1.72 us was in six cases of fifteen. The upper part of the range was the likelier, as the runs show too. The row on which I had to go [rows 8] showed a stretch busy 6.3 of 7.0 us that stayed at 0.51; I should have weighed it against the hope that covered stretches recover. Rival (3), 73 to 76 us a unit at 0.18, had the size right, but not its reason: the clock is at 0.91 or more for 47 of the 76.5 us of even this unit, and part of the excess is the minimum's.
- **The two-element minimum** was an unnamed small step of the walk (scores 4 and 5 ready at 15.3, exponentials at 16.9, with a reduction of 1.22 us between), and is 1.63, 1.62 and 0.87 at tiles 4, 5 and 7: 3.6 us a unit more than three times the undisturbed 0.16. That is a second term that was mis-sized. I looked at GpSimd only as a queue and not as a neighbour of VectorE. The Trainium skill, "SBUF — State Buffer", section "Who interferes with whom", says that a VectorE instruction with two inputs in SBUF contends with a GpSimd instruction that reads SBUF, and that the ports they share are an exclusive lock. The trace agrees: the two end within 0.01 or 0.02 us of each other in the three cases above. Keeping it off gave 12 to 31 us in the changed order.
- **Step (e) was wrong in its reason.** I had project(Q) wait for the low weights behind shares(7). In the trace shares(7) ends at 456.29 and the weights 2.2 us later, while PE aggregates from 455.38 to 459.03: both are covered. What PE waits for there is the copy out of a turned bank (1.98) and tile 6's shares (1.34). The stretch came out near its forecast all the same (10.36 for 10.85), which was luck.
- **The prices**: exponential of 512 at 683 ns (0.69 forecast), ScalarE's accumulator read 0.10 (from its start at 450.02 to the next activation at 450.12; 0.08 to 0.10 taken), predicated copy 0.45 (0.43 taken), last share 3.60 (4.5 taken, below my 4.1 to 4.6). VectorE, ScalarE and GpSimd sums 38.5, 34.6 and 32.4 (38, 38 and 36). The 1.92 us for 4,608 columns does not go with the 0.23 us for 512 beside it, which would give 2.07, but with the 0.86 for four passes; little hangs on it.
- **What would show it**: the period of 65 to 72 us was too low. "PE busy near two thirds" was wrong, it is 60.00 of 76.46, 78%, and mostly by a slip: I set PE's work of 44 to 45 us, a sum by spacing, against a busy time that was 54.05 us for the same sum of 45. The low clock adds to it, since slowed matmuls are busy longer. Its idle time is 16.5 us; the gaps that the walk names add up to 15.9, and the 22 compared unlike things. GpSimd is busy 42% of the unit and not over half.
- **The rule against the change** ("GPSIMD Engine Reference", 4.1 Engine selection, of the Trainium skill: elementwise work of two inputs belongs on VectorE, since GpSimd is about twice as slow). The ratio here is 3.60 against 1.50 us, for two VectorE multiplications by a scalar per partition, but to follow the rule costs 26 us. GpSimd's division isn't free, leaving it out gave 63; on VectorE it stood ahead of maxima and copies that cost more.

## What to carry to other kernels

When an edit turns work that one engine could run ahead of into a cycle through three engines (scores, maximum, exponential, next scores), walk the queues in their written order and look for a small copy of another stage queued behind the cycle's long operations: moving three such copies was worth 131 us here, while moving the division to the engine that does it in less than half the time cost 26. Price every gap of TensorE twice, once as idle time and once as the slowed matmuls that may follow it, and don't read busy share as work. Look at more than one unit before you say what a gap does to the clock. And try a local edit in the order in which it is to live: the same two lines gained 31 us in one queue order and lost 32 in another.

## What the runs showed of the hardware that I had not expected

- A VectorE minimum of two elements takes as long as GpSimd's running multiplication has left, 1.18 us on average over 63 (0.16 undisturbed). It is not alone. With the division on VectorE, a multiplication of 128 elements takes 0.62 us on average where one of 256 takes 0.35; at the place of the 128 GpSimd runs two additions of a bias (331.68 to 334.36 us; the two multiplications 333.49 to 334.65). The diagonals out of E (L944) take up to 1.45 us and 396 ns on average in the changed kernel, at most 294 and on average 288 with the division off GpSimd.
- The same gap of PE at the same place of the same kernel is followed now by the full rate and now by half of it: 1.72 us in the changed kernel by 2.8 us for twelve matmuls in nine units, by 4.49 in two and by 5.39 in four; 2.8 us with the copies first and the later shares by 1.09 us for eight transposes in nine units and by 1.97 in three. Behind 1.53 us it was 1.09 in all twelve.
- A kernel with 46 more matmuls a unit on its busiest engine was 64 us faster than the one without.
